# Value weights of layer 0 in four quarters, and loads of the last head pair at other places

**Profile.** One profiled execution on the slowest core, in us unless ns is written; L12 is line 12 of the kernel. 1 busy time (PEld: TensorE's weight loads), 2 busy tenths in 40 slices (PEclk: granted clock), 3 DMA queues, 4 the chain that ended last, 5 costly groups with the idle time before them and its releaser, 6 DMA issues.

```text
span 1581.7 us, 22369 instructions; the slowest of 8 cores (1566.8 to 1581.7 us)
## 1 busy us (share of the span) xinstructions
PE 1479.0 (94%) x7232; PEld 650.8 (41%) x7376; DVE 700.3 (44%) x1218; ACT 645.9 (41%) x901; POOL 165.5 (10%) x249
## 2 busy tenths in 40 slices
PE   2999999999999999999999799955999999999998
PEld 1543444444444444444444344422444444444443
DVE  3544545546335355465551122655433002445555
ACT  2523455544444545545445333433410332633330
POOL 0101011010110110101102000143500000000000
PEclk9999999999999999999999999988999999999999
DMA  8544555555465655555557752654500001022223
GB/s 172 128 97 74 118 111 117 108 120 106 105 140 134 125 109 118 111 118 104 120 101 132 156 124 64 181 172 160 160 1 0 1 0 54 8 67 75 71 75 81
DMA packets 88800, 158.85 MB, mean 100 GB/s; under 512 B 19360, under 2 KB 29736, under 8 KB 87280
## 3 DMA queue, kind: packets, MB, share of 16 engines
q0 software_dynamic: 29520, 54.54, 22.8%
q1 hardware_dynamic: 58880, 102.84, 21.4%
q10 hardware_dynamic: 288, 0.03, 0.0%
HBM read 186.47 MB, written 25.43 MB: 134 GB/s over the span
## 4 chain that ended last, share of the span: by engine, by line
PE 82%; DMA 7%; DVE 4%; issue 3%; ACT 2%; SPq 1%; POOL 1%; DVEq 0%; ACTq 0%; POOLq 0%
PE PS L750 20%; PE PS L760 9%; PE PS L964 7%; PE PS L810 7%; PE PS L928 7%; PE PS L684 6%; PE PS L793 4%; PE PS L911 3%; PE PS L901 3%; PE PS L938 3%; PE PS L874 3%; PE PS L663 3%; DMA WV<-Wv0b 2%; PE PS L730 2%; DMA recs<-rc 1%
## 5 line engine op out<-in xcount | busy, mean ns | idle before, releaser
L1311 ACT ACTIVATE ET<-PS,negB 128x1024 bf16<-128x1024 f32 (+1 forms) x320 | 311.5, 1025 | 298.1 <-PE PS L793 298.1
L750 PE MATMUL PS<-XN,WR 128*128 128x512 bf16 x1494 | 354.9, 379 | 7.5 <-DVE mx L1028 2.3
L750 PEld LDWEIGHTS PS<-XN,WR 128*128 128x128 bf16 x1536 | 142.5, 98 | 191.0 <-issue 36.9
L760 PE MATMUL PS<-H,WR 128*128 128x512 bf16 x746 | 177.5, 379 | 2.6 <-DVE mx L1028 0.8
L810 PE MATMUL PS<-ET,VX 128*65 128x512 bf16 (+3 forms) x640 | 144.4, 348 | 0.0
L1300 ACT ACTIVATE TH<-PS 128x512 f32<-128x512 f32 x128 | 76.3, 597 | 157.5 <-PE PS L750 97.5
L1043 DVE SCALAR_TENSOR_TENSOR PB<-TH,PS 128x512 bf16<-128x512 f32 x96 | 65.9, 687 | 124.0 <-ACT TH L1300 124.0
L684 PE MATMUL PS<-XN,WR 128*128 128x512 bf16 x496 | 116.3, 379 | 3.4 <-issue 1.1
L928 PE MATMUL PS<-Q,K 128*128 128x512 bf16 x502 | 114.2, 379 | 2.1 <-ACT ET L1405 1.6
L964 PE MATMUL PS<-ET,VO 128*128 128x512 bf16 x501 | 113.7, 379 | 0.6
L760 PEld LDWEIGHTS PS<-H,WR 128*128 128x128 bf16 x768 | 71.4, 98 | 94.6 <-issue 16.8
(11 more groups left out here) (124 smaller groups left out, 1492.4 us busy)
## 6 DMA issues: line engine op xcount, KB each, us to landing
WLAND<-WselT SPq DMA_DIRECT2D x128, 256.0 KB, 3.8
WR<-wgb POOLq DMA_DIRECT2D x48, 256.0 KB, 4.2
WR<-wub POOLq DMA_DIRECT2D x48, 256.0 KB, 3.8
WR<-wdb POOLq DMA_DIRECT2D x48, 256.0 KB, 5.6
XL<-x SPq DMA_DIRECT2D x16, 512.0 KB, 6.7
RB<-recs SPq DMA_DIRECT2D x64, 128.0 KB, 3.7
X<-x1park SPq DMA_DIRECT2D x32, 256.0 KB, 3.8
outT<-X SPq DMA_DIRECT2D x32, 256.0 KB, 3.2
```

Of the source, the lines that this page charges most:

```text
L750: mm = t.matmul(FB(n), W[:, k, :], XN[:, k, ds(hf * 1024 + b * 512, 512)], start=(k == 0), stop=(k == EC - 1))
L760: mm = t.matmul(FB(n), W[:, k, :], H[:, hc, ts(b, 512)], start=(hc == 0), stop=(hc == HCH - 1))
L1311: s.activation(ET[:, g % 2, a, :, c0:512], PS3[:, 2 * a:2 * a + 2, c0:512], AF.Exp, bias=negB[:, 2 * hp + a:2 * hp + a + 1], scale=0.125). ...
```

**Timings so far.**

| | us |
|---|---|
| median of 3 timed runs (1581.77 to 1819.39) | 1582.09 |
| the profiled execution | 1583.19 |
| its span, slowest core (2) | 1581.7 |
| TensorE busy in the span | 1479.0 (94%) |
| DMA share on core 2, 10 to 20, 20 to 29, 29 to 34, 34 to 40.4 us | 1.00, 1.02, 0.99, 0.70 |
| issue to landing, median: `WV0` halves | 32.2 |
| issue to landing, median: `x` tiles | 6.7 |
| TensorE's wait at L730 (`wv` unit) in the last pair: cores 0, 1, 2, 3, 6 | 3.3, 1.3, 8.2, 0.5, 1.2 |
| TensorE busy between 896 and 912 us, cores 2 and 4 | 7.77 and 13.36 of 16 |
| TensorE busy between 990 and 1110 us, core 2 | 80.95 of 120 |

**Reference program.**

```python
# layer 0
xn = layernorm(x)
s  = causal attention(xn; 16 heads, scaled q and k, softmax) @ Wo + bo   # v = xn @ Wv + bv
g  = silu(ffn(xn))               # gate and up 1024 -> 3072, down 3072 -> 1024, int weights
x  = x + s * g
# layer 1
xn = layernorm(x)
s  = attention by exp(-distance^2), softmax over all keys, v, then @ Wo + bo
g  = silu(weighted mix of 8 adapters applied to xn)
x  = x + s * g
```

**Patch.** The value weights come in four quarters of 256 columns instead of two halves of 512; GpSimd issues each when the one before it has landed. The first four tiles take the quarters one after the other (16 units of 256 columns, a bank each), the other tiles keep two units of 512.

In the last head pair: the four pieces of `X1` are issued at steps 144, 145, 148 and 149 instead of all at 141, the gate `GB` at step 154 instead of 146. GpSimd issues `WOH[0]` first, then `WOH[1]`, and the four pieces of `WO0` last, each after a `wv` unit; before, `WO0` came first. The unit `bo`, which reads `WO0`, is the last of the side work instead of place 7, and the `wv` and `vb` units move up by a place.

```diff
-AUX_LAST = {0: ("bm", 0), 7: ("bo", 0)}
-for _n, _j in enumerate((14, 15, 16, 17, 24, 25, 26, 27, 34, 35, 36, 37, 44, 45, 46, 47)):
+AUX_LAST = {0: ("bm", 0)}
+for _n, _j in enumerate((13, 14, 15, 16, 23, 24, 25, 26, 33, 34, 35, 36, 43, 44, 45, 46)):
     AUX_LAST[_j] = ("wv", _n)
-AUX_LAST.update({48: ("vb", 0), 49: ("vb", 1)})
+AUX_LAST.update({47: ("vb", 0), 48: ("vb", 1), 49: ("bo", 0)})
...
-    V_ORDER = ([(n, h) for h in range(2) for n in range(4)]
-               + [(n, h) for n in range(4, TTILES) for h in range(2)])
-    TURN_AT = {0: 1, 1: 2, 2: 3, 7: 4}
+    V_ORDER = ([(n, 256 * q, 256) for q in range(4) for n in range(4)]
+               + [(n, 512 * h, 512) for n in range(4, TTILES) for h in range(2)])
+    NV = len(V_ORDER)
+    TURN_AT = {0: 1, 1: 2, 2: 3, 13: 4}
...
+        def load_quarter(n, q):
+            e.dma_start(out=X1[n % 2][:, 2 * q:2 * q + 2, :],
+                        in_=xT_d[n, :, 2 * q:2 * q + 2, :]).then_inc(d_x1[n % 2], 16)
...
-            if s == 141:
+            if s in (144, 145, 148, 149):
                 e.wait_ge(f_mm, LAST_XN + 1)
-                load_x1(0)
-            if s == 146:
+                load_quarter(0, (144, 145, 148, 149).index(s))
+            if s == 154:
                 e.wait_ge(f_ev, UNIT["bm", HP, 0] + 1)
...
-        for half in range(2):
-            e.dma_start(out=WV0[:, :, ts(half, 512)], in_=Wv0_d[:, :, ts(half, 512)]
-                        ).then_inc(d_wv0[half], 16)
+        for q in range(4):
+            if q:
+                e.wait_ge(d_wv0[q - 1], 16)
+            e.dma_start(out=WV0[:, :, ts(q, 256)], in_=Wv0_d[:, :, ts(q, 256)]
+                        ).then_inc(d_wv0[q], 16)
...
+        MERGE_AT = ([LAST_XN] * 2 + [UNIT["bm", HP, 0]] * 2
+                    + [UNIT["wv", HP, n] for n in (0, 2, 4, 6)])
+
         def merge_load(i):
-            if i < 4:
+            if i < 2:
+                e.wait_ge(f_ev, UNIT["k", HP - 1, 3] + 1)
+                e.dma_start(out=WOH[0][:, ts(i, 4), :], in_=Wo1_d[0, :, ts(i, 4), :]
+                            ).then_inc(d_woh[0], 16)
+            elif i < 4:
+                e.wait_ge(s_mm, 20 * (HP - 1))
+                e.dma_start(out=WOH[1][:, ts(i - 2, 4), :], in_=Wo1_d[1, :, ts(i - 2, 4), :]
+                            ).then_inc(d_woh[1], 16)
+            else:
                 e.wait_ge(f_mm, LAST_XN + 1)
-                e.dma_start(out=WO0[:, 2 * i:2 * i + 2, :], in_=Wo0_d[:, 2 * i:2 * i + 2, :]
+                e.dma_start(out=WO0[:, ts(i - 4, 2), :], in_=Wo0_d[:, ts(i - 4, 2), :]
                             ).then_inc(d_wo0, 16)
...
-            if extra < 8 and free > (LAST_XN if extra < 6 else UNIT["bm", HP, 0]):
+            if extra < 8 and free > MERGE_AT[extra]:
                 merge_load(extra)
...
         def values(u):
-            n, half = V_ORDER[u]
+            n, col, width = V_ORDER[u]
             t.wait_ge(tr_cp, 2 * (n + 1))
             if u >= 4:
                 t.wait_ge(v_cp, u - 3)
             for c in range(EC):
-                mm = t.matmul(BK(4 + u % 4), XN[:, c, ts(n, 128)],
-                              WV0[:, c, ts(half, 512)], start=(c == 0),
+                mm = t.matmul(BK(4 + u % 4, 0, width), XN[:, c, ts(n, 128)],
+                              WV0[:, c, ds(col, width)], start=(c == 0),
                               stop=(c == EC - 1))
```

More of the change, by code:

```diff
@@ L322, in build @@
     d_xl = [sem(f"d_xl{i}") for i in range(4)]
-    d_wv0 = [sem("d_wv0a"), sem("d_wv0b")]
+    d_wv0 = [sem(f"d_wv0{q}") for q in range(4)]
     d_wo0 = sem("d_wo0")
@@ L379, in block_end @@
         return yq // 4 * 20 + LAST_OF_QB[yq % 4]
-    V_ORDER = ([(n, h) for h in range(2) for n in range(4)]
-               + [(n, h) for n in range(4, TTILES) for h in range(2)])
-    TURN_AT = {0: 1, 1: 2, 2: 3, 7: 4}
+    V_ORDER = ([(n, 256 * q, 256) for q in range(4) for n in range(4)]
+               + [(n, 512 * h, 512) for n in range(4, TTILES) for h in range(2)])
+    NV = len(V_ORDER)
+    TURN_AT = {0: 1, 1: 2, 2: 3, 13: 4}
     for n in range(4, TTILES - 1):
-        TURN_AT[2 * n] = n + 1
+        TURN_AT[16 + 2 * (n - 4)] = n + 1
     BLOCK_AT = {block_end(yq): yq for yq in range(4 * HP)}
@@ L463, in recips_in @@
                             ).then_inc(d_rb, 16)
+        def load_quarter(n, q):
+            e.dma_start(out=X1[n % 2][:, 2 * q:2 * q + 2, :],
+                        in_=xT_d[n, :, 2 * q:2 * q + 2, :]).then_inc(d_x1[n % 2], 16)
         def load_x1(n):
             for q in range(4):
-                e.dma_start(out=X1[n % 2][:, 2 * q:2 * q + 2, :],
-                            in_=xT_d[n, :, 2 * q:2 * q + 2, :]).then_inc(d_x1[n % 2], 16)
+                load_quarter(n, q)
         def merged_spill(n):
@@ L583, in run_gpsimd @@
         op.then_inc(vones, 1)
-        e.wait_ge(v_mm, 16)
+        e.wait_ge(v_mm, 24)
         for l in range(RING):
@@ L669, in bank_for @@
             if n < 2:
-                t.wait_ge(v_cp, 32)
+                t.wait_ge(v_cp, NV)
             else:
@@ L816, in run_tensor @@
         turn(0)
-        for u in range(32):
+        for u in range(NV):
             if u in TURN_AT:
                 turn(TURN_AT[u])
-            if u == 0 or u == 4:
+            if u < 16 and u % 4 == 0:
                 t.wait_ge(d_wv0[u // 4], 16)
@@ L1273, in values @@
         def values(u):
-            n, half = V_ORDER[u]
+            n, col, width = V_ORDER[u]
             s.wait_ge(v_mm, u + 1)
-            s.copy(VX[:, 4 * half:4 * half + 4, n, :, 0:64],
-                   BK(4 + u % 4).rearrange("p (h a k) -> p h a k", h=4, a=2)
+            s.copy(VX[:, col // 128:(col + width) // 128, n, :, 0:64],
+                   BK(4 + u % 4, 0, width).rearrange("p (h a k) -> p h a k", a=2, k=64)
                    ).then_inc(v_cp, 1)
@@ L1289, in run_scalar @@
                 values(u - 1)
-        values(31)
+        values(NV - 1)
         s.wait_ge(d_const, 16 * 11)
```

**After the run.** Run time went up by 0.69%.

The changed kernel took 1592.09 us (median of 4 runs, 1590.98 to 1593.93) beside 1581.77 us for the kernel before, measured with it (median of 3, 1580.27 to 1582.09): ratio 1.0069, 95% interval 1.0049 to 1.0089, so 0.7% slower. Runs in which the cores of a die show a lower clock than the rest (1819.39 us of the kernel before is one) are left out of every time and ratio from here on.

What follows compares the result with a forecast made beforehand. The prediction took TensorE's own path as the bound, with the landing of the last value weights setting the end of the start stage. Sum: 1582.1 - 8 (last head pair) - 3 (start) = 1571 us, range 1564 to 1580.

Steps and rivals of the forecast that it cites:

- This wait should go, 8 us on core 2: Last head pair: moving loads of x and output weights removes TensorE's 8.23 us wait; 8 us on core 2, under 4 on others.
- a collision with another trip, together with shorter rows: Strongest slow side: half-long rows land the last quarter 10 us late, later loads collide with another trip: 1586 us.
- 3 us at the start: Start, up to the first projection: value weights in quarters gain 3 us on every core.
- the 3.4 us that were forecast: Start: work behind the last landing, some 6.9 us with halves, is half of that with quarters, giving 3.4 us.
- 1 us more or less: Start: landing of the last quarter, about 1 us either way from smaller packets and three gaps against less shared x transfers.

**Why the prediction was wrong.**

The forecast was 1571 us: 8 us from a wait in the last head pair and 3 us from the start, with 1564 to 1580 as the range. The kernel took 1592.1, 0.7% more than before.

**The main cause: the loads of the last head pair were moved onto the spills of the merged weights.** A spill is the store of a merged weight from one of four buffers to DRAM, 128 KB, on SyncE's queue. With the output weights `WO0` and the transposed x (`X1`) issued between the `wv` units, which merge these weights, the spills took 9.6 us in the median instead of 3.7 on the slowest core. There the one that mattered was also issued 21.9 us after its buffer had been filled instead of 11.7, because SyncE first issues a trip of the sums (softmax sums to DRAM, reciprocals back) and a piece of `X1`. VectorE waited for the buffer and TensorE for VectorE: 3.8 to 6.0 us on seven of eight cores, with a granted clock of 0.50 in the 3.5 us behind it on the slowest core. The last pair grew from 115.9 to 123.1 us (mean of the cores), 7.2 of the 8.7 us that the mean span grew. Three runs show it. With the loads moved and the value weights still in halves the kernel lost 0.64%, with a last pair of 123.4 us. With four more buffers, the loads where the change put them and the spills as slow, the wait was gone and the loss fell to 0.22%. With `WO0` alone put back to its early place the wait was gone too and the last pair took 116.7 us.

**"This wait should go, 8 us on core 2"** is the step that failed. The prediction took the wait of 8.2 us at the second `wv` unit for what the moved loads cost, and put what they would cost at their new places at nothing. On the changed kernel that wait is still there on every core, 1.3 to 6.1 us, mean 3.2, where it was 0.5 to 8.2 with a mean of 2.7. The 8.2 was the largest of eight in one execution, not a level: in eleven other executions of the kernel before, on one chip, each of the eight cores was the slowest at least once. And the trip was not freed: a load of 512 KB for `WOH` was still issued 1.1 us ahead of a hop of 4 KB in the trip of the block ahead, which took 7.46 us, and SyncE issues one trip behind the other. A smaller part may be TensorE's own: a bias unit of 1.74 us that used to lie ahead of the wait was moved to the end of the pair, so TensorE came to the wait earlier. No run moved that unit alone.

**The crowd was only moved.** The prediction asked where the loads would stop hurting, and not who else uses the DMA engines where they went. It named a collision with another trip, together with shorter rows, as the way to the slow side, at 1586 us, and left that outside its range; the collision that came was with the spills, and the kernel was slower than that. With `X1` put back and `WO0` left late TensorE's wait for the spills went, but it waited 9.7 us on the mean for the trip at the second `wv` unit, and the kernel lost 0.70%.

**"3 us at the start"**: the mechanism was right, a term was mis-sized, and the gain measured was 0.2 us (first projection at 93.4 us on the mean of the cores for 93.6). From the last landing to the first projection the quarters take 51.3 us on the slowest core, halves took 54.7: the 3.4 us that were forecast. The landing was put at 1 us more or less; it came 4.7 us later there. The windows of that core show why (stretch, length, TensorE's busy time, granted clock, DMA share, GB/s):

```profile
20.60:23.70 3.10, 2.58 (x17) 1.00 0.24 95
23.70:29.50 5.80, 4.90 (x34) 1.00 1.16 181
29.50:32.00 2.50, 1.77 (x17) 1.00 0.84 207
32.00:37.30 5.30, 1.88 (x18) 0.98 0.84 105
37.30:39.70 2.40, 1.79 (x9) 0.50 0.05 7
39.70:44.40 4.70, 3.12 (x25) 0.91 0.89 113
```

The first, third and fifth stretch are those in which no quarter was moving, 2.4 to 3.1 us each; GpSimd issued the next ones at 21.43, 30.41 and 38.09 us, each behind the landing of the one before. Transfers of x filled the third; in the first the DMA share is 0.24, in the fifth 0.05. The kernel before has 1.00, 1.01 and 0.86 in the three stretches 6 to 20.6, 20.6 to 30 and 30 to 39.7 us. The Trainium skill, page "DMA: Bandwidth & Descriptors", section "Anatomy of one DMA — SWDGE (gpsimd) path", gives a transfer a fixed cost of about 2.0 us; the gaps of 2.4 to 3.1 us here are of that size. The shorter rows cost nothing: the packets of GpSimd's queue filled 37.8% of the engines' first 50 us in twice as many packets, 38.7% before. With the quarters issued all at once the first projection began at 90.7 us on the mean instead of 93.6, so the estimate of 3 us holds for that form.

**What stays open.** Quarters alone, each issued when the one before had landed, lost 0.38% though their start was only 0.2 us later in the mean; quarters issued at once lost nothing that can be measured, but did not gain their 2.9 us either. The head pairs behind took 776 us in both, against 774.6 with halves and the new last pair and 772.3 in the profile of before. That profile is a quick example of its kernel: its mean span of 1572.0 us lies below that of all 25 executions of the kernel before that the experiments' ratios rest on (1572.6 to 1577.2, two chips). So part of what the columns grew against it need not come from the change; in the two runs that left the last pair's code as before, it took 118.8 and 116.7 us, not 115.9. One wait in the fourth pair (up to 6 us) and the one at the second `wv` unit (0.5 to 10 us) vary from core to core in kernels with the same code there. Whether quarters lengthen them was not settled. Nor do the two parts simply add: alone they lost 0.38% and 0.64%, together 0.69%, though the intervals (0.23 to 0.53, 0.52 to 0.77, 0.49 to 0.89) leave room for a sum.

**What to carry to other kernels.**

A load that is taken off one wait can land on another: before it is moved, list what else is on the DMA engines at the new place, which buffer waits for it, small transfers with few buffers first, and what the issuing engine has to issue ahead of them. A wait that is 8 us on one core and 1 us on the next is not a level to be gained; read it on every core. When a transfer is split to have its first part early, queue the parts together: here waiting for each landing left a gap of 2.4 to 3.1 us per part ahead of the last one.

**What the runs showed of the hardware that was not expected.**

A transfer of 4 KB took 7.46 us beside one of 512 KB and three of 256 KB that GpSimd had begun within 2 us of it, and one of 128 KB took 11.82 us beside transfers of 512 KB from GpSimd and SyncE; 128 KB took 3.7 us in the median where no 512 KB transfer was issued. Rows of 512 B written instead of 1024 B did not cost engine time: twice the packets (4160 for 2080), 37.8% of the engines instead of 38.7%. Behind a wait of 5.25 us the granted clock stood at 0.50 for 3.5 us.
